# Attention and routed experts in one kernel: GpSimd splits the maxima, the routing is cut into pieces, the padding is written early

### Which function is being tuned?

```python
# x (4, 512, 128); 16 heads of 8; 8 experts, top 2, hidden 352
def attn(x):                                  # x is layer-normed
    q, k, v = rope(x @ wq), rope(x @ w_down @ wk_up), x @ w_down @ wv_up
    s = where(key_page <= query_page, q k^T / sqrt(8), lowest)      # pages of 32
    return softmax(s) @ v @ wo

def ffn(xf):                                  # xf: 2048 layer-normed rows
    scores = softmax(xf @ gate_w.T)
    _, sel = top_k(scores + expert_bias, 2)
    for each row t, each chosen e:            # rows sorted by expert
        r = xf[t] * scores[t, e]
        out[t] += (silu(r @ w1[e]) * (r @ w3[e])) @ w2[e]

x = x + attn(layernorm(x))
x = x + ffn(layernorm(x))
```

### What was edited?

- The four split instructions move from VectorE to GpSimd, and the `shift` step of each unit comes one step later (`SHIFT_LATER`). GpSimd's work during attention is taken from the common order of steps, and `send` steps send the two copies of one tile of rows at a time.
- The routing of each batch is spread anew; the choice is cut into `choose` and `pick`, the scaling into two halves of the tiles. The third batch has its `ranks` in step 65 instead of 67, and VectorE norms it in place of GpSimd.
- Padding of all eight experts is written by SyncE as soon as the counts of three batches are known, ahead of the first block, 640 rows for each expert instead of 128; the fourth batch's rows are sent over it. Before, SyncE and ScalarE wrote it after the counts of all four.
- Result rows have a ring of 8 instead of 4. The results in DRAM lie by partition, so that a batch is one load with 2 KB in a row instead of two loads; the four loads are issued from SyncE and ScalarE.
- Both tables of blocks come from one function.

```diff
+PADS = T + P
+YRING = 8
-    pad = np.zeros((P, ROW), np.float32)
+    pad = np.zeros((PADS, ROW), np.float32)
-        "c_dest": (np.arange(2)[None, None] * NB * T + np.arange(NT)[None, :, None] * P
-                   + np.arange(P)[:, None, None]).astype(np.int32),
+        "c_dest": ((np.arange(2)[None, None] * P + np.arange(P)[:, None, None]) * NT
+                   + np.arange(NT)[None, :, None]).astype(np.int32),
-        y_rows = of_block_area(4, E)
-        where = of_block_area(4, 1).bitcast(U32)
+        y_rows = of_block_area(YRING, E)
+        where = of_block_area(YRING, 1).bitcast(U32)
+        y_tok = y_dram.rearrange("(k p t) e -> p k t e", k=2, t=NT)
+        def load_results(queue, b):
+            if b < 2:
+                for k in range(YRING):
+                    queue.wait_ge(y_sent[k], 16 * len(range(k, NBLK, YRING)))
+            queue.dma_start(y_sb[:, :, tiles(b), :], y_tok[:, :, tiles(b), :]).then_inc(y_loaded[b], 16)
 # SyncE
-            def pad_even():
-                sp.wait_ge(table_ready, 1)
-                for e in range(0, NE, 2):
-                    row = sp.value_load(free_row[0:1, e:e + 1], min_val=e * REGION, max_val=(e + 1) * REGION - P)
-                    sp.dma_start(rows_dram[ds(row, P), :], c_pad).then_inc(pad_saved, 16)
+            def pad(e):
+                sp.wait_ge(rows_counted, 1)
+                row = sp.value_load(free_row[0:1, e:e + 1], min_val=e * REGION, max_val=(e + 1) * REGION - PADS)
+                sp.dma_start(rows_dram[ds(row, PADS), :], c_pad).then_inc(pad_saved, 16)
...
-                if n == 0:
-                    sp.wait_ge(early_ready, 1)
-                    sp.wait_ge(rows_sent, 16 * 2 * QT * (NB - 1))
-                if n == EARLY:
-                    sp.wait_ge(table_ready, 2)
-                    sp.wait_ge(rows_sent, 16 * 2 * NT)
-                    sp.wait_ge(pad_saved, 16 * (NE + 1))
+                if n in FIRST_OF_TABLE:
+                    i = FIRST_OF_TABLE.index(n)
+                    sp.wait_ge(table_ready, 2 * i + 1)
+                    sp.wait_ge(rows_sent, 16 * 2 * QT * (NB - 1 + i))
...
+            for e in range(NE):
+                pad(e)
             for n in range(4):
                 load_block(n)
             for what, n in LAST_STEPS:
                 if what == "turn blk" and n + 4 < NBLK:
                     load_block(n + 4)
-                elif what == "pads":
-                    pad_even()
-            for k in range(4):
-                sp.wait_ge(y_sent[k], 16 * len(range(k, NBLK, 4)))
-            y_tok = y_dram.rearrange("(k t p) e -> k p t e", k=2, p=P)
-            for b in range(NB):
-                for k in range(2):
-                    sp.dma_start(y_sb[:, k, tiles(b), :], y_tok[k, :, tiles(b), :]).then_inc(y_loaded[b], 16)
+            for b in (0, 2):
+                load_results(sp, b)
 # GpSimd
+            def split_maxima(u):
+                own, done = negmax[:, u % 2], 4 * u
+                pool.wait_ge(max_read, NM * (u + 1))
+                if u:
+                    pool.wait_ge(bank_filled, filled("shift", u - 1))
+                nc.gpsimd.tensor_copy(shift[:, 0], own).then_inc(shift_step, 1)
+                pool.wait_ge(shift_step, done + 1)
+                nc.gpsimd.tensor_tensor(shift_rest[:], own, shift[:, 0], ALU.subtract).then_inc(shift_step, 1)
+                pool.wait_ge(shift_step, done + 2)
+                nc.gpsimd.tensor_copy(shift[:, 1], shift_rest[:]).then_inc(shift_step, 1)
+                pool.wait_ge(shift_step, done + 3)
+                nc.gpsimd.tensor_tensor(shift[:, 2], shift_rest[:], shift[:, 1], ALU.subtract).then_inc(shift_step, 1)
+                pool.wait_ge(shift_step, done + 4)
-            def send_rows(b):
+            def send_rows(m):
+                b, j = divmod(m, QT)
                 pool.wait_ge(place_ready, b + 1)
-                for j in range(QT):
-                    for k in range(2):
-                        pool.wait_ge(rows_ready, (b * QT + j) * 2 + k + 1)
-                        nc.gpsimd.indirect_dma_start(
+                if m == QT * (NB - 1):
+                    pool.wait_ge(pad_saved, 16 * (NE + 1))
+                for k in range(2):
+                    pool.wait_ge(rows_ready, 2 * m + k + 1)
+                    nc.gpsimd.indirect_dma_start(
...
-            normalise(2)
-            split(2)
-            split(3)
-            normalise(3)
-            split(4)
-            split(5)
-            for b in range(NB - 1):
-                second_deviation(b)
-                second_norm(b)
-                send_rows(b)
+            for what, n in STEPS:
+                if what == "stats":
+                    normalise(n)
...
+                elif what == "split":
+                    split_maxima(n)
+                elif what == "out":
+                    second_deviation(n)
+                elif what == "norm2" and n < NORMS_BY_POOL:
+                    second_norm(n)
+                elif what == "send":
+                    send_rows(n)
 # ScalarE
-            def scale_rows(b):
+            def scale_rows(b, js):
...
-            def pad_odd():
-                act.wait_ge(table_ready, 1)
-                for e in range(1, NE, 2):
-                    row = act.value_load(free_row[0:1, e:e + 1], min_val=e * REGION, max_val=(e + 1) * REGION - P)
-                    act.dma_start(rows_dram[ds(row, P), :], c_pad).then_inc(pad_saved, 16)
...
+            for b in (1, 3):
+                load_results(act, b)
 # VectorE: split_maxima is gone, choose is cut before max_index
+                if n == 0 and u >= 2:
+                    dve.wait_ge(shift_step, 4 * (u - 1))
                 dve.wait_ge(max_scores, m + 1)
...
+                if b == NB - 2:
+                    nc.vector.tensor_copy(free_row[:], expert[0:1, 1]).then_inc(rows_counted, 1)
...
-                if n >= 4:
-                    dve.wait_ge(y_sent[k], n // 4 * 16)
+                if n >= YRING:
+                    dve.wait_ge(y_sent[n % YRING], n // YRING * 16)
 # the order
+SHIFT_LATER = 1
+NORMS_BY_POOL = 2
-    at = [(4 * (u + 1), "shift", u) for u in range(NU)] + [(4 * (u + 3) + 2, "heads", u) for u in range(NU - 1)]
-    at += [(2, "stats", 2), (12, "stats", 3)]
+    at = [(4 * (u + 1) + SHIFT_LATER, "shift", u) for u in range(NU)] + [(4 * (u + 3) + 2, "heads", u) for u in range(NU - 1)]
+    at += [(5, "stats", 2), (16, "stats", 3)]
...
-    chain = ("attn", "out", "norm2", "turn", "logits", "gate exp", "choose", "scale", "ranks")
-    for b, when in ((0, (27, 29, 31, 33, 35, 36, 37, 38, 39)), (1, (43, 45, 47, 49, 50, 51, 52, 53, 54)),
-                    (2, (59, 60, 61, 63, 64, 65, 65, 66, 67))):
+    chain = ("attn", "out", "norm2", "turn", "logits", "gate exp", "choose", "pick", "scale", "scale others", "ranks")
+    for b, when, sent in ((0, (27, 28, 29, 32, 33, 34, 35, 36, 37, 37, 38), (40, 41, 42, 44)),
+                          (1, (43, 44, 45, 48, 49, 50, 51, 52, 53, 53, 54), (56, 57, 58, 60)),
+                          (2, (59, 60, 61, 62, 63, 63, 64, 64, 65, 65, 65), (66, 66, 67, 67))):
+        at += [(g, "send", QT * b + j) for j, g in enumerate(sent)]
         at += [(g, what, b) for g, what in zip(when, chain)]
-    at += [(41, "experts", 1), (57, "experts", 2), (68, "early table", 0)]
+    at += [(41, "experts", 1), (57, "experts", 2), (67, "table", 0)]
...
-    for what, k in (("attn", 1), ("out", 1), ("norm2", 2), ("turn", 1), ("logits", 1), ("gate exp", 0), ("choose", 2),
-                    ("scale", 0), ("ranks", 1), ("late table", 0), ("pads", 1)):
+    for what, n, k in (("attn", 3, 0), ("out", 3, 1), ("norm2", 3, 2), ("turn", 3, 0), ("logits", 3, 1), ("gate exp", 3, 0),
+                       ("choose", 3, 1), ("pick", 3, 1), ("ranks", 3, 0), ("scale", 3, 0), ("scale others", 3, 1),
+                       ("send", 12, 0), ("send", 13, 0), ("table", 1, 1), ("send", 14, 0), ("send", 15, 1)):
```

More of the change, by code:

```diff
@@ L248, in build_block @@
         xn2_ready, route_step, gate_exp = sem("xn2_ready"), sem("route_step"), sem("gate_exp")
+        early_set = sem("early_set")
         taken_ready, rows_ready, place_ready = sem("taken_ready"), sem("rows_ready"), sem("place_ready")
-        best_found = sem("best_found")
+        best_found, rows_counted = sem("best_found"), sem("rows_counted")
         rows_sent = sem("rows_sent")
-        early_step, early_ready = sem("early_step"), sem("early_ready")
         table_step, table_ready = sem("table_step"), sem("table_ready")
@@ L257, in build_block @@
         hidT_ps, hidT_copied, down_done, y_ready = sem("hidT_ps"), sem("hidT_copied"), sem("down_done"), sem("y_ready")
-        y_sent = [sem(f"y_sent{k}") for k in range(4)]
+        y_sent = [sem(f"y_sent{k}") for k in range(YRING)]
         y_loaded = [sem(f"y_loaded{b}") for b in range(NB)]
@@ L346, in _ @@
                     mask_rows(2)
```

(168 more changed lines are left out.)

### What does the profiler show before the change?

How to read it: one execution, slowest core, us unless ns; L and a number is a source line. 1 busy time by engine, 2 the same in 40 slices (tenths; PEclk the granted TensorE clock), 3 DMA queues, 4 the chain that set the end, 5 groups by cost and what they waited for, 6 DMA issues and landing times.

```text
span 395.0 us, 6388 instructions
## 1 busy us (share of the span) xinstructions
PE 300.1 (76%) x1884; PEld 166.5 (42%) x1884; DVE 234.4 (59%) x705; ACT 163.6 (41%) x329; POOL 116.0 (29%) x124
## 2 busy tenths in 40 slices
PE   3764256978889896798858888869968699999920
PEld 1331022324435442344423343226845578778710
DVE  4549186678777888778786874613457133433405
ACT  1101000545447564465563655735652245444400
POOL 1413041135023410254002440430416444434420
PEclk9968556779999999899978996687997899999975
DMA  7024835321023113177000700011213322122028
GB/s 222 32 83 146 233 135 157 91 59 43 32 92 121 44 43 91 37 199 257 10 2 15 189 1 3 28 42 26 53 37 76 86 55 56 47 62 63 20 72 247
DMA packets 28888, 32.65 MB, mean 83 GB/s; under 512 B 4986, under 2 KB 26621, under 8 KB 28127
## 3 DMA queue, kind: packets, MB, share of 16 engines
q1 hardware_dynamic: 20936, 22.69, 20.1%
q10 hardware_dynamic: 5648, 5.34, 4.9%
q0 software_dynamic: 2272, 4.22, 3.3%
HBM read 23.64 MB, written 9.46 MB: 84 GB/s over the span
## 4 chain that ended last, share of the span: by engine, by line
PE 51%; DVE 20%; SPq 9%; DMA 9%; issue 6%; POOL 3%; ACT 1%; ACTq 1%; POOLq 0%; DVEq 0%
PE ps_b L1151 11%; DVE negmax L699 8%; PE ps_o L1063 7%; PE ps_a L1024 7%; PE ps_b L1047 6%; PE ps_a L1168 6%; SPq L304 4%; PE ps_a L1162 3%; DMA k_dram<-parts 2%; POOL rows_dram L460 2%; DMA stack<-shiftT 2%; PE ps_m L1071 2%; PE ps_m L992 2%; PE ps_b L988 2%; SPq L298 2%
## 5 line engine op out<-in xcount | busy, mean ns | idle before, releaser
L699 DVE TENSOR_REDUCE negmax<-ps_a 128x1 f32<-128x512 f32 (+3 forms) x176 | 108.3, 640 | 27.7 <-PE ps_a L1024 25.8
L540 ACT ACTIVATE work<-ps_b 128x1024 f32<-128x1024 f32 (+3 forms) x128 | 83.8, 703 | 85.7 <-PE ps_b L1047 85.0
L1024 PE MATMUL ps_a<-stack 96*128 96x512 bf16 (+3 forms) x256 | 69.9, 331 | 27.6 <-DVE negmax L699 24.3
L1047 PE MATMUL ps_b<-stack 99*128 99x512 bf16 (+3 forms) x256 | 61.5, 328 | 2.7 <-ACT work L540 1.9
L1151 PE MATMUL ps_b<-stack 128*128 x156 | 56.7, 488 | 1.1 <-ACT stack L594 0.7
L1024 PEld LDWEIGHTS ps_a<-stack 96*128 96x128 bf16 x256 | 22.3, 101 | 81.8 <-DVE negmax L699 63.7
L486 POOL DMA_INDIRECT y_dram<-stack x39 | 38.2, 980 | 54.6 <-DVE stack L915 45.0
L460 POOL DMA_INDIRECT rows_dram<-rows,place x32 | 31.2, 974 | 76.9 <-DVE place L810 68.1
L1063 PE MATMUL ps_o<-work,v_aug 128*32 128x128 f32 (+3 forms) x512 | 52.3, 484 | 0.0
L910 DVE TENSOR_TENSOR stack<-ps_b,stack 128x352 f32<-128x352 f32 x39 | 20.5, 525 | 26.9 <-ACT stack L600 26.6
L1168 PE MATMUL ps_a<-stack 128*128 (+1 forms) x234 | 33.9, 283 | 0.0
(11 more groups left out here) (147 smaller groups left out, 315.3 us busy)
## 6 DMA issues: line engine op xcount, KB each, us to landing
stack<-k_dram SPq DMA_DIRECT2D x27, 128.0 KB
stack<-q_dram SPq DMA_DIRECT2D x9, 384.0 KB
stack<-L_ffn_w ACTq DMA_DIRECT2D x2, 1408.0 KB, 15.8
stack<-rows_dram SPq DMA_DIRECT2D x39, 64.5 KB
stack<-y_dram SPq DMA_DIRECT2D x8, 256.0 KB, 4.8
k_dram<-parts SPq DMA_DIRECT2D x12, 128.0 KB, 1.8
q_dram<-parts SPq DMA_DIRECT2D x12, 128.0 KB, 1.8
stack<-c_qrows SPq DMA_DIRECT2D x3, 384.0 KB
```

Of the source, the lines that this page charges most:

```text
L540: nc.scalar.activation(prob[:, v % 2, 2 * j:2 * j + 2, 0:n], ps_b2[:, j, :, 0:n], ACT.Exp, scale=SCALE).then_inc(exp_done, 1)
L699: nc.vector.tensor_reduce(to[:, a:a + nh, qt], ps_a[:, m % 2, 0:nh * P * (qt + 1)].rearrange("p (a k) -> p a k", a=nh), AXX, ALU.max, nega ...
L1024: last = nc.tensor.matmul(ps_a[:, m % 2, a * keys:(a + 1) * keys], qs(b, h, qt * P, P, SHIFT_ROW), ks(b, h, 0, keys, SHIFT_ROW), start=Tru ...
L1047: last = nc.tensor.matmul(ps_b2[:, j, a, 0:T - kt * P], ks(b, h, kt * P, P, ROWS), qs(b, h, kt * P, T - kt * P, ROWS), start=True, stop=True)
```

### How fast was the old version?

| what | before |
| --- | --- |
| median of 3 runs (range) | 398.72 us (395.68 to 402.63) |
| profiled execution: time, span | 397.14 us, 395.0 us |
| granted TensorE clock, mean | 0.869 of full speed |
| PE busy | 300.1 us (76%) |
| DVE busy | 234.4 us (59%) |
| ACT busy | 163.6 us (41%) |
| POOL busy | 116.0 us (29%) |
| share of the chain that ended last: PE, DVE, SPq, DMA | 51%, 20%, 9%, 9% |

### What was predicted before the run?

TensorE was taken to set the pace in attention, VectorE close behind. The terms 10 + 2 + 6 + 3 = 21 us off 398.7 were taken as 17, as other waits would replace some: 382 us, range 371 to 394.

### What happened to the run time?

The edit cost 2.4% of the run time.

The changed kernel took 407.05 us (median of 4 runs, 405.56 to 408.41); the kernel before, run beside it, 398.48 us. The ratio is 1.0238 with a 95% interval of 1.0161 to 1.0316: slower (the interval leaves open whether by more than 2%), where 382 us had been forecast.

A forecast was written before the change was run, and what follows sets the result against it.

The forecast's parts named there:

- attention, 10 us off: In attention, TensorE's wait for VectorE's split goes, and part of its wait for maxima: about 10 us off over sixteen units.
- The hand-over, 2 us off: From attention to the expert blocks: third batch routed two steps earlier, rows sent in pairs, but larger pads ahead: 2 us at most.
- The fourth batch, 6 us off: In the expert blocks: pads leave ScalarE's queue and a ring of eight removes waits on result writes: about 6 us off.
- The end, 3 us off: At the end: four result loads on two queues, in 2 KB pieces, instead of eight on one, save about 3 us.
- The way to the other side: Pads at 103 GB/s hold block 0 some 15 us, sends delay splits, attention gains nothing: about 405 us; slower by over 2%, 0.06.

### Why was the prediction wrong?

**The main cause.** The change loads the third and fourth batch's keys one unit later, in SyncE's order behind a shift that itself comes a step later. TensorE reaches the first unit of each batch before the keys and waits 5.6 and 6.8 us. With the late loads of queries and keys issued one unit earlier and nothing else changed, the kernel took 390.21 us instead of 407.05 us, the waits for keys were gone, and attention was 14 us shorter. That is more than the whole loss of 8.6 us; without those late loads the change is faster than the kernel before, by 2.8% (ratio 0.9724, 0.9621 to 0.9828; by the medians, 390.21 and 397.26 us, by 1.8%). Most of the wait needs the later shift as well: the kernel before, with its late saves and loads one unit later and nothing else, waited only 2.9 us for keys. It still took 405.02 us instead of 397.26 us, since its attention matmuls took 172.3 us instead of 164.2 at a granted clock of 0.86 instead of 0.91; why the clock was lower, no run shows.

**The step that failed: attention, 10 us off.** The prediction priced the wait that the change removes, TensorE's wait for VectorE's split, and put the wait for late keys at nothing: it did not look at what the later shift carries with it. The diff changes `LOAD_AFTER`, which names the unit behind whose shift SyncE issues the loads of a batch's queries and keys, and the sum left that out. The trace of before had most of what was needed: the key loads of the third batch take 5.83 us to issue and begin right behind the shift, at 118.66 us, and unit 8, the first of that batch, begins at 139.1 us, some 20 us later. One unit there is 12 us and one step about 3 us; the 5 us that are left do not even hold the issue, and the keys need 3.9 us more to land (142.8 to 146.65 us in the changed kernel). Measured, attention went from 195.6 us to 210.1 us.

**The size of the split's gain.** The direction was right: with the loads early, putting the split back on VectorE and the shift back in its old step made the kernel 18 us slower (408.58 against 390.21 us). Only 6.7 us of that is TensorE's idle time in attention, where 10 us had been forecast; 12.0 us is the same matmuls at a granted clock of 0.84 instead of 0.89, which the prediction did not count. And against the kernel before nothing of the gain is left: attention with the split on GpSimd and early loads is as long as there, to within 1 us. Two things took the gain back. First, waits moved: the 13.4 us for the split are gone, but waits for VectorE to read `ps_m`, the one bank that the turned shift, the projections and the routing share, grew from 3.7 to 11.5 us and waits for maxima from 10.2 to 12.5 us (both sums from TensorE's waits in attention, before and after; with early loads 11.2 and 12.2 us). Second, idle time fell by 4.7 us with early loads, and TensorE's busy time for the same matmuls rose by 4.6 us, with the granted clock at 0.89 instead of 0.91. What in the new order of steps takes so much that moving the split only makes up for it was not tried alone and stays open.

**The hand-over, 2 us off.** From the last heads' turn to block 0 it is 3.7 us instead of 3.1. The large pads cost about 3 us there: with early loads, and six of the eight pads at 128 rows, TensorE's wait for block 0 fell from 3.26 to 0.26 us. So the earlier routing of the third batch was worth about what I had counted (its last rows are sent 4.2 us ahead of the last heads' turn instead of 2.3), and the pads ate it. The DMA of the rows' last send took 5.26 us to land in the changed kernel, with the pads in flight beside it, and 2.37 us before, without them. The Trainium skill's page "DMA: Bandwidth & Descriptors", section "Queues, rings and completion order", says that each DMA engine takes packets from its queues in turn; the two landing times agree with that.

**The fourth batch, 6 us off.** The number came out: from block 0 to the first load of results it is 109.9 us instead of 116.2, 6.3 us less. The reason holds for half of it. VectorE's idle time for result writes still on their way, 32.7 us with a ring of four, is gone, and so is TensorE's wait of 3.4 us for a block's transposed copy; with new waits of 2.1 and 1.4 us for the fourth batch's routing, TensorE's idle time fell from 14.0 to 11.0 us. The other 3.3 us are TensorE's busy time for the same 584 matmuls, 98.9 us instead of 102.2 at a granted clock of 0.95 instead of 0.93, which the prediction did not count: that part is luck.

**The end, 3 us off.** Wrong by almost all of it: 13.6 us instead of 13.7. The loads of results were issued in 1 us instead of 5.36 us, but issuing was not what set the end. With all four loads in flight at once, the first batch's data came 5.2 us after the first issue instead of 4.1, so the adds began 1.2 us later; they then took 5.7 us in a row instead of 7.0. What the last loads gained, the first one lost.

**The way to the other side.** The prediction gave 405 us for the slower case, close to the 407 us measured, but by a wrong mechanism: pads holding back block 0 by 15 us, and splits delayed by sends. Around the pads the DMA moved 215 GB/s (263.6 to 278.4 us), not the 103 GB/s of the old pads' stretch, and they held block 0 by 3 us, not 15. TensorE had no wait for GpSimd's split in attention at all. A number that comes out near is no support for its reason.

### What carries over to other kernels?

When a step in a shared order is moved, list everything that stands behind it in the same engine's program, the DMA issues on a queue first, and check for each load that its issue, its landing and its first use still fit. A prefetch distance counted in steps of another stage changes with that stage. When waits are taken from an engine, look at its idle time and at its busy time for the same instructions: with the keys in time, TensorE's idle time in attention fell by 4.7 us here, and its busy time grew by 4.6 us.

### What did the runs show of the hardware?

- The same 1,220 or so attention matmuls kept TensorE busy for 164.2, 168.9, 170.6, 172.3 and 180.9 us in five kernels, at granted clocks of 0.91, 0.89, 0.88, 0.86 and 0.84 over the stretch (a mixture of the levels of 1.2 and 2.4 GHz). The spread of 16.7 us is larger than any wait that was moved here (13.4 us for the split). It does not follow the idle time: 30.5 us of idle came with a clock of 0.86 and 31.4 us with 0.91.
- Four loads of 512 KB, in pieces of 2 KB, delivered the first batch 5.2 us after the first issue, although all four were issued within 1 us; of eight loads of 256 KB issued one after another over 5.36 us, the two of the first batch had come after 4.1 us.
- Behind the same wait the granted clock stayed low for very different times, in one profile of each of two kernels: after 3.1 us of waiting for maxima it was 0.50, for some 5 us in the kernel before (TensorE resumed at 205.1 us, and the clock was 1.00 from 210 us), for some 20 us in the same kernel with later loads (208.4 to 228 us).
